# The last stage of an attention and expert kernel: half batches finished in a written order, late ones between early ones

## The chip, the cores and the metric

The kernel runs on one core of a Trainium2 chip. Its time is the device time of one execution in microseconds (us). The engines are PE (matrix products), DVE (vector), ACT (activations), POOL (GpSimd) and SP, which here only issues transfers. Each runs its own list of instructions in order, and they meet at semaphores.

## What is computed

Four blocks, each with a residual and a layer norm, over an input of 8 batches x 1024 tokens x 256 channels: causal attention, a gated mixer, an attention over the batches' axis, and a layer of experts. Only the end of the last block is touched:

```python
shared = _silu(gu[:, :Is]) * gu[:, Is:] @ shared_down_w
shared = shared * jax.nn.sigmoid(x @ shared_gate_w)
...
pos = jnp.take_along_axis(jnp.cumsum(onehot, axis=0) - 1, e_flat[:, None], axis=1)[:, 0]
slot = jnp.minimum(pos, CAPACITY)
...
y = out_e[e_flat, slot] * w_flat[:, None]
y = jnp.where((pos < CAPACITY)[:, None], y, jnp.zeros_like(y))
y = y.reshape(T, TOP_K, H).sum(axis=1)
return (y + shared).reshape(B, S, H)
...
x = _layernorm(x + _L1_ffn_ref(...), axis=-1)
```

Each token goes to 8 of 64 experts, and each expert takes the first 128 tokens that name it. Tokens further back find all experts full: they get the shared expert's output alone.

## The kernel before

The work is cut into 16 half batches ("halves", 0 to 15) of 512 tokens, 4 tiles of 128 tokens each. A routing stage has left in memory, for each half, the slots of its tokens, their weights, and one number, `least`: the smallest count of tokens that any expert held before this half. Where `least` is at least 128 (`CAP`) all experts are full, and the half needs no rows of the experts. With this input halves 0 to 4 need rows and halves 5 to 15 need none. The routing stage has also computed x plus the shared expert (`base`) of the even halves; the odd ones' is left to the last stage.

The last stage, `phase_finish`, has two jobs, which one list of steps interleaves.

- Shared expert of the 8 odd halves, one in a step (`s`): PE turns x, multiplies by the up and gate weights in four parts (`up`), and by the down weights (`down`); ACT takes tanh, DVE multiplies (`inner`, four times) and at last adds gate, product and x into `base` (`add_shared`, in the next step); SP stores `base` and loads the x of the step after.
- Finishing of all 16 halves (`f`, then `g`): SP loads `base` of the half into one of the `acc` buffers (`load_base`). POOL reads `least`, and where rows are needed gathers them with 32 indirect transfers into a `got` buffer, one for each tile and choice, waits for them, and raises `fetched`. DVE waits for `fetched`, reads `least` too (`fetched_rows`), adds the 32 weighted rows (`add_rows`, a quarter after each `inner` while shared steps last, all at once behind them) and takes mean and variance (`moments`). POOL then makes four small operations (`factors`), ACT scales and shifts (`norm`), SP stores the result.

Before, half n is finished in step n + 2 (`LAG = 2`), in the order 0 to 15: so the five halves with rows come in steps 2 to 6, and ten halves, 6 to 15, come after the last shared step. POOL works through fetch n, then `factors` of n - 1. There are two `got` buffers, four `acc` buffers, and two sets of means and factors; `fetched_rows` waits until `norm` of two halves back is done (`y_set`). POOL's list is a loop over two halves (`halves`), while DVE, ACT and SP have every step written out.

Of the kernel before, what the change touches and what calls it, by code (L numbers as in the profile page):

```python
# [10 lines left out]
ALU = mybir.AluOpType  # L11
# [2173 lines left out]

def phase_finish(nc, x_att, shared_gate_w, held, c_ident, slots_y, slot_d, weight_d, base_d, out):
# [7 lines left out]
    last = Half(B - 1, 1)  # L2194
    last_shared = Half(B // 2 - 1, 1)
    step = lambda n: Half(n // 2, n % 2)
    LAG = 2
    BUFS = 4

    def all_steps(eng, body):  # L2200


        for n in range(2 * B + LAG):
            body(step(n) if n < B else None, step(n - LAG) if n >= LAG else None, step(n - LAG - 1) if n > LAG else None)
        body(None, None, last)

    with ExitStack() as ctx:
# [20 lines left out]
        mean = [m.sb(f"mean{u}", [P, JT, 2]) for u in range(2)]  # L2228
        var, neg_rstd = m.sb("var", [P, JT]), m.sb("neg_rstd", [P, JT])
        rstd = [m.sb(f"rstd{u}", [P, JT]) for u in range(2)]  # L2230
        offset = [m.sb(f"offset{u}", [P, JT]) for u in range(2)]
        power, eps, minus = m.sb("power", [P, JT]), m.sb("eps", [P, JT]), m.sb("minus", [P, JT])
        beat, idle = m.sb("beat", [P, 1]), m.sb("idle", [P, 1])
# [14 lines left out]
        slot_set, weight_set = m.sem("slot_set"), m.sem("weight_set")  # L2248
        acc_in = m.sems("acc_in", BUFS)
        got_in = m.sems("got_in", 2)  # L2250
        beats = m.sem("beats")
        fetched = m.sem("fetched")
        acc_set = m.sem("acc_set")
# [9 lines left out]
        def _(sp):  # L2263
            sp.dma_start(ident[:, :], c_ident).then_inc(ident_in, 16)
            sp.dma_start(xin[0][:, :, :], xs[0, 1]).then_inc(x_in[0], 16)

            def load(s):
                sp.dma_start(xin[s.slot][:, :, :], xs[s.n, 1]).then_inc(x_in[s.slot], 16)

            load(Half(0, 1))  # L2270
            sp.dma_start(wg[:, :, :], shared_gate_w.rearrange("(k p) e -> p k e", p=P), allow_slow_non_contiguous=True).then_inc(const_in, 16)
# [6 lines left out]
            def load_base(f):  # L2278
                src = bases[f.n]
                if f.slot == 1:  # L2280
                    sp.wait_ge(base_out, 16 * (f.uses + 1))
                sp.dma_start(acc[f.n % BUFS][:, :, :], src).then_inc(acc_in[f.n % BUFS], 16)

            sp.dma_start(slots[:, :, :], slot_d.rearrange("n p k -> p n k")).then_inc(slots_in, 16)
            sp.dma_start(weights[:, :, :], weight_d.rearrange("n p k -> p n k")).then_inc(slots_in, 16)
            load_base(Half(0, 0))

            def body(s, f, g):
                if s is not None and s.n > 0:
                    store(s.plus(-1))  # L2290
                    if s.n != last_shared.n:
                        load(s.plus(1))
                    if s.n in (1, 2):
                        load_base(step(2 * s.n - 1))
                    if s.n == 1:
                        load_base(step(2))
                if g is not None:
                    dst = outs[g.uses, g.slot]
                    sp.wait_ge(y_set, g.n + 1)
                    sp.dma_start(dst, y[g.slot][:, :, :]).then_inc(y_out[g.slot], 16)  # L2300
                    if g.n + BUFS < 2 * B:
                        load_base(step(g.n + BUFS))
                if s is not None and s.n == last_shared.n:
                    store(s)

            all_steps(sp, body)
# [4 lines left out]
        def _(pool):  # L2311
            for u in range(2):
# [6 lines left out]
            pool.wait_ge(preset, 6)  # L2319

            def carry(after):

                at_least(pool, beats, after)
                pool.tensor_tensor(beat[:, :], idle[:, :], idle[:, :], ALU.add).then_inc(beats, 1)  # L2324

            pool.wait_ge(slots_in, 32)
            carry(0)

            def factors(f):
# [3 lines left out]
                pool.tensor_tensor(var[:, :], mean[f.slot][:, :, 1], eps[:, :], ALU.add).then_inc(norm_set, 1)  # L2333
                pool.wait_ge(norm_set, at + 1)
                pool.tensor_tensor(rstd[f.slot][:, :], var[:, :], power[:, :], ALU.pow).then_inc(norm_set, 1)  # L2335
                pool.wait_ge(norm_set, at + 2)
                pool.tensor_tensor(neg_rstd[:, :], rstd[f.slot][:, :], minus[:, :], ALU.mult).then_inc(norm_set, 1)  # L2337
                pool.wait_ge(norm_set, at + 3)
                pool.tensor_tensor(offset[f.slot][:, :], mean[f.slot][:, :, 0], neg_rstd[:, :], ALU.mult).then_inc(norm_set, 1)  # L2339

            def body(f, more):
                least = pool.value_load(slots[0:1, f.n, JK:JK + 1], min_val=0, max_val=N)  # L2342

                with pool.If(least < CAP):  # L2344
                    pool.tensor_copy(slot_i[f.slot][:, :], slots[:, f.n, 0:JK]).then_inc(slot_set, 1)
                    pool.wait_ge(slot_set, f.n + 1)
                    carry(f.n + 1)
                    for i in range(JK):
                        pool.indirect_dma_start(  # L2349
                            got[f.slot][:, i, :], None, slots_y,  # L2350
                            bass.IndirectOffsetOnAxis(ap=slot_i[f.slot][:, i:i + 1], axis=0),
                            bounds_check=E * CAP - 1, oob_is_err=False).then_inc(got_in[f.slot], 16)
                    pool.wait_ge(got_in[f.slot], 16 * JK * (f.uses + 1))
                pool.sem_inc(fetched, 1)
                if number(f) > 0:
# [248 lines left out]
```

## Time and profile before

| | |
|---|---|
| median of 3 runs | 3102.75 us (3100.82 to 3103.5) |
| the profiled execution | 3105.84 us, span 3104.4 us |
| busy share of the span | PE 78%, DVE 70%, POOL 50%, ACT 38% |
| the last stage | from 2766.16 us, where POOL's first operation starts, to the end: 338.2 us |

The span is what the profiler records from the first instruction to the last. The shares are over all stages, and say little of the last one: its limits are read from its own stretch.

### The profile page before, as it was taken

Reading aid. Unit: us, or ns where it says so; the run is one execution under the profiler, and the core shown is the slowest. Engines: PE = TensorE matmul, PEld = TensorE weight load, DVE = VectorE, ACT = ScalarE, POOL = GpSimd, SP = SyncE. Lnnn points to the kernel's source line nnn. Section 1 sums busy time; section 2 is a strip of 40 time slices with the busy share of each in tenths; the row PEclk is TensorE's granted clock in tenths of the full one; section 3 lists DMA queues with packets and bytes.
Section 4 is the critical chain, followed back from the end, with each engine's and each line's share of the span. In section 5 each row is a group of like instructions: output and inputs, shape, how many; then the busy total and the mean of one; then the engine's idle time right before and its main releaser. Section 6 shows DMA issues by size and latency. Waiting matters only on the chain. (4 is left out here: it accounts for less than half of the span.)

```text
span 3104.4 us, 48980 instructions
## 1 busy us (share of the span) xinstructions
PE 2429.8 (78%) x13688; PEld 1423.6 (46%) x13688; DVE 2171.4 (70%) x3983; ACT 1184.8 (38%) x2079; POOL 1563.5 (50%) x2146
## 2 busy tenths in 40 slices
PE   7887699999999999778876777776468880888644
PEld 4554244444344444256654655554245550755322
DVE  5777588778778788346661999999959990224544
ACT  2333166666666666645552222222111110531103
POOL 6777233333333333323330487788707775247762
PEclk9888699999999999989997999888579995989777
DMA  4554623333333333132225011111024322964215
GB/s 132 182 169 149 160 79 110 99 95 108 92 106 104 93 110 89 37 99 81 81 68 198 27 41 41 41 41 37 31 78 139 105 62 77 362 222 141 63 35 163
DMA packets 294293, 321.82 MB, mean 104 GB/s; under 512 B 56675, under 2 KB 242009, under 8 KB 292054
## 3 DMA queue, kind: packets, MB, share of 16 engines
q1 hardware_dynamic: 272854, 285.47, 29.9%
q0 software_dynamic: 21248, 33.95, 3.5%
q8 instruction: 102, 1.67, 0.2%
q14 instruction: 89, 0.73, 0.1%
HBM read 220.37 MB, written 122.69 MB: 111 GB/s over the span
## 5 line engine op out<-in xcount | busy, mean ns | idle before, releaser
L788 DVE TENSOR_REDUCE att_neg<-att_ps_ring 128x1 f32<-128x512 f32 (+3 forms) x1216 | 745.4, 656 | 190.3 <-PE att_ps_ring L690 154.8
L757 ACT ACTIVATE att_probs<-att_ps_t 128x1024 f32<-128x1024 f32 (+3 forms) x768 | 582.4, 808 | 367.3 <-PE att_ps_t L707 362.5
L687 PE MATMUL att_ps_ring<-att_K,att_Q 96*128 96x512 bf16 (+3 forms) x1536 | 456.8, 339 | 31.6 <-DMA att_V<-v_aug 29.8
L707 PE MATMUL att_ps_t<-att_Q,att_K 99*128 99x512 bf16 (+3 forms) x1536 | 359.0, 329 | 18.9 <-issue 11.3
L721 PE MATMUL att_ps_o<-att_probs,att_V 128*32 128x512 f32 (+3 forms) x3072 | 331.6, 504 | 1.7 <-POOL att_probs L664 1.0
L663 POOL TENSOR_TENSOR att_beat<-att_idle 128x1 f32<-128x1 f32 x512 | 100.6, 196 | 416.7 <-ACT att_probs L757 416.3
L687 PEld LDWEIGHTS att_ps_ring<-att_K,att_Q 96*128 96x128 bf16 x1536 | 146.7, 99 | 340.0 <-DVE att_neg L788 225.1
L1309 POOL TENSOR_TENSOR ax_pv<-ax_v,ax_pr 128x2048 f32<-128x2048 f32 x60 | 221.0, 3683 | 14.8 <-DVE ax_o L1576 12.5
L1796 POOL DMA_INDIRECT slots_x<-rt_to_send,rt_to_slot x160 | 188.1, 1176 | 50.7 <-issue 50.7
L664 POOL TENSOR_SCALAR_AFFINE_SELECT att_probs<-att_probs 128x256 f32<-128x256 f32 x512 | 208.8, 408 | 0.2
L690 PE MATMUL att_ps_ring<-att_mask_q,att_identb 128*128 128x128 bf16 x1024 | 206.3, 226 | 0.0
L2349 POOL DMA_INDIRECT fin_got<-slots_y,fin_slot_i x160 | 162.9, 1018 | 49.8 <-issue 49.8
L2386 PE MATMUL fin_ps_h<-fin_xT,shr_wgu 128*128 128x512 f32 x256 | 125.8, 644 | 78.9 <-DVE fin_hid L2474 78.9
L652 POOL TENSOR_TENSOR att_y_sb<-att_o_sb,att_inv_wide 128x512 f32<-128x512 f32 x64 | 80.0, 1271 | 210.9 <-DMA att_inv_wide<-inv_d 210.9
L707 PEld LDWEIGHTS att_ps_t<-att_Q,att_K 99*128 99x128 bf16 x1536 | 129.5, 98 | 122.0 <-ACT att_probs L757 28.0
L1525 DVE TENSOR_TENSOR ax_prod<-ax_ps_q,ax_kd 128x2048 f32<-128x2048 f32 x64 | 145.3, 2281 | 33.4 <-ACT ax_kd L1468 31.5
L1373 PE MATMUL ax_ps_in<-ax_wi,ax_xT 128*128 128x256 f32 x512 | 145.9, 417 | 6.1 <-DMA ax_bias_rows<-ax_bias_part 6.1
L1312 POOL TENSOR_TENSOR ax_pv<-ax_pv 128x1024 f32<-128x1024 f32 x60 | 147.3, 2455 | 4.7
L1533 DVE TENSOR_REDUCE ax_sc<-ax_prod 128x128 f32<-128x2048 f32 x64 | 145.7, 2277 | 0.0
L1855 PE MATMUL rt_ps_h<-rt_xT,shr_wgu 128*128 128x512 f32 x256 | 128.7, 656 | 19.6 <-DVE rt_hid L2004 19.6
L256 PE MATMUL qkv_ps_qk<-qkv_w,qkv_xT 128*128 128x512 f32 x256 | 127.8, 657 | 0.7 <-ACT qkv_xT L341 0.7
L1407 PE MATMUL ax_ps_oo<-ax_wo,ax_oT 128*128 128x256 f32 x256 | 94.9, 505 | 41.3 <-ACT ax_oT L1482 41.3
(251 smaller groups left out, 4636.8 us busy)
## 6 DMA issues: line engine op xcount, KB each, us to landing
q_parts<-qkv_parts SPq DMA_DIRECT2D x64, 384.0 KB, 3.6
att_Q<-q_parts SPq DMA_DIRECT2D x192, 128.0 KB, 2.7
att_K<-q_parts SPq DMA_DIRECT2D x192, 128.0 KB, 2.7
v_aug<-qkv_va SPq DMA_DIRECT2D x16, 1024.0 KB, 6.6
att_V<-v_aug SPq DMA_DIRECT2D x32, 512.0 KB, 4.5
att_inv_wide<-inv_d SPq DMA_DIRECT2D x32, 512.0 KB
ex_wgu<-fn_expert_gate_up_w_dram SPq DMA_DIRECT2D x64, 256.0 KB, 4.1
qkv_xin<-in_L_attn_x_dram SPq DMA_DIRECT2D x16, 512.0 KB, 6.7
```

Source lines behind the costliest of these rows:

```text
L664: pool.affine_select(on_diagonal, on_diagonal, [[0, 2], [1, P]], ALU.is_ge, zero, base=0, channel_multiplier=-1).then_inc(kept, 1)
L687: mm = pe.matmul(bank[:, at * w:(at + 1) * w], Q[s.slot][0:KROWS, j, i * P:(i + 1) * P], K[s.slot][0:KROWS, j, HALF * c:HALF * c + w], sta ...
L690: mm = pe.matmul(bank[:, (at + 1) * w - P:(at + 1) * w], identb[:, :], mask_q[:, :], start=False, stop=True)
L707: mm = pe.matmul(ps_t[:, hp, x, 0:w], K[s.slot][0:KROWS + SPLITS, j, kt * P:(kt + 1) * P], Q[s.slot][0:KROWS + SPLITS, j, q0:q0 + w], star ...
L721: mm = pe.matmul(ps_o[2 * D * j:2 * D * (j + 1), q0 - HALF * c:HALF], V[s.slot][:, kt, 2 * D * j:2 * D * (j + 1)], probs[:, a % BUFS, j, 0 ...
L757: act.activation(probs[:, a % BUFS, 2 * hp:2 * hp + 2, 0:w], ps_t[:, hp, :, 0:w], ACT.Exp, scale=SCALE).then_inc(exp_done, 1)
L788: dve.tensor_reduce(neg[:, c, :].rearrange("p (j i) -> p j i", i=KT)[:, heads.start:heads.stop, i], bank[:, 0:len(heads) * w].rearrange("p ...
L1309: pool.tensor_tensor(pv[k % 2][:, :, :, :], v[s.slot][:, :, :].rearrange("p s (h d) -> p s h d", d=D), pr[s.slot][:, t, :, :].unsqueeze(3) ...
L1312: pool.tensor_tensor(pv[k % 2][:, 0:S1 // 2, :, :], pv[k % 2][:, 0:S1 // 2, :, :], pv[k % 2][:, S1 // 2:S1, :, :], ALU.add).then_inc(pv_se ...
L1373: pe.matmul(bank, xT[of.slot][:, t, c, :], wi[:, c, f0:f1], start=(c == 0), stop=False)
L1796: pool.indirect_dma_start(slots_x, bass.IndirectOffsetOnAxis(ap=to_slot[s.slot][:, i:i + 1], axis=0), to_send[s.slot][:, i // TOPK, :], No ...
L2349: pool.indirect_dma_start(got[f.slot][:, i, :], None, slots_y, bass.IndirectOffsetOnAxis(ap=slot_i[f.slot][:, i:i + 1], axis=0), bounds_ch ...
```

## The change

`ORDER` lists the halves in the order of the steps: 6, 8, 0, 10, 2, 12, 4, 14 beside the eight shared steps, then 1, 5, 3, 7, 9, 11, 13, 15. Half `ORDER[n]` is added and measured in step n itself, without a lag, and normed in step n + 2. A third `got` buffer and a fifth `acc` buffer are there, three sets of means and factors, and a semaphore of its own for each step's gather, weights and sums. POOL's `factors` run two steps behind instead of one, its list is written out for all 16 steps, and a gather waits until the sums three steps back are measured. `fetched_rows` waits for the `norm` of three steps back. The bases of the first five places are loaded at the start of the stage; `slots` is loaded ahead of x. The last `add_shared` stands ahead of `moments` of its step.

```diff
-    LAG = 2
-    BUFS = 4
...
-        for n in range(2 * B + LAG):
-            body(step(n) if n < B else None, step(n - LAG) if n >= LAG else None, step(n - LAG - 1) if n > LAG else None)
-        body(None, None, last)
+    ORDER = (6, 8, 0, 10, 2, 12, 4, 14, 1, 5, 3, 7, 9, 11, 13, 15)
+    STEPS = 2 * B
+    BUFS = 5
+    GOTS = 3
+    places = [Place(n, half) for n, half in enumerate(ORDER)]
...
+        for n in range(STEPS + 2):
+            body(Half(n // 2, n % 2) if n < B else None, places[n] if n < STEPS else None, places[n - 2] if n > 1 else None)
...
-        got = [m.sb(f"got{u}", [P, JK, C]) for u in range(2)]
+        got = [m.sb(f"got{u}", [P, JK, C]) for u in range(GOTS)]
...
+            def body(f):
+                least = pool.value_load(slots[0:1, f.half, JK:JK + 1], min_val=0, max_val=N)
+
+                with pool.If(least < CAP):
+                    at_least(pool, stat_set, 2 * JT * (f.n - GOTS + 1))
+                    pool.tensor_copy(slot_i[f.slot][:, :], slots[:, f.half, 0:JK]).then_inc(slot_set[f.n], 1)
...
+                    pool.wait_ge(got_in[f.n], 16 * JK)
+                pool.sem_inc(fetched, 1)
...
-                if number(f) > 0:
-                    factors(f.plus(-1))
-
-            halves(pool, B, body)
-            factors(last)
...
+            for n in range(STEPS + 2):
+                if n < STEPS:
+                    body(places[n])
+                if n > 1:
+                    factors(places[n - 2])
...
-                at_least(dve, y_set, f.n - 1)
+                at_least(dve, y_set, f.n - 2)
...
+                if s is not None and s.n == last_shared.n:
+                    add_shared(s)
                 if f is not None:
                     moments(f)
-                if s is not None and s.n == last_shared.n:
-                    add_shared(s)
```

How it moves the instructions shows on two engines. POOL's list before, from the gather of half 1 on (`fin_got1` is the second row buffer, `COMPARE_AND_BRANCH` jumps over the gather where `least` is 128 or more):

```order
L2342 TENSOR_LOAD fin_slots
L2342 ISA x2
L2344 COMPARE_AND_BRANCH
L2345 COPY fin_slot_i1<-fin_slots 128x32
L2324 TENSOR_TENSOR fin_beat<-fin_idle 128x1
L2349 DMA fin_got1<-slots_y,fin_slot_i1 128x256 x32
L2344 UNCONDITIONAL_BRANCH
L2333 TENSOR_TENSOR fin_var<-fin_mean0,fin_eps 128x4
L2335 TENSOR_TENSOR fin_rstd0<-fin_var,fin_power 128x4
L2337 TENSOR_TENSOR fin_neg_rstd<-fin_rstd0,fin_minus 128x4
L2339 TENSOR_TENSOR fin_offset0<-fin_mean0,fin_neg_rstd 128x4
```

Behind every gather stands one `factors`, and then the next gather. POOL's list in the change, from the end of the first `factors` (of place 0, half 6) through step 3 (half 10, whose gather is jumped over):

```order
L2354 TENSOR_TENSOR fin_offset0<-fin_mean0,fin_neg_rstd 128x4
L2329 TENSOR_LOAD fin_slots
L2329 ISA x2
L2331 COMPARE_AND_BRANCH
L2333 COPY fin_slot_i1<-fin_slots 128x32
L2323 TENSOR_TENSOR fin_beat<-fin_idle 128x1
L2337 DMA fin_got0<-slots_y,fin_slot_i1 128x256 x32
L2331 UNCONDITIONAL_BRANCH
L2348 TENSOR_TENSOR fin_var<-fin_mean1,fin_eps 128x4
L2350 TENSOR_TENSOR fin_rstd1<-fin_var,fin_power 128x4
L2352 TENSOR_TENSOR fin_neg_rstd<-fin_rstd1,fin_minus 128x4
L2354 TENSOR_TENSOR fin_offset1<-fin_mean1,fin_neg_rstd 128x4
```

Between two gathers that run, there now stand two `factors` and one gather that is jumped over. SP's list before, from the start of the stage:

```order
L2264 DMA fin_ident<-c_ident 128x128
L2265 DMA fin_xin<-x_att 128x4x256
L2268 DMA fin_xin<-x_att 128x4x256
L2271 DMA fin_wg<-in_L_ffn_shared_gate_w_dram 128x2x1
L2284 DMA fin_slots<-slot_d 128x16x33
L2285 DMA fin_weights<-weight_d 128x16x32
L2282 DMA fin_acc<-base 128x4x256
L2276 DMA base<-fin_base 128x4x256
L2268 DMA fin_xin<-x_att 128x4x256
```

And in the change:

```order
L2269 DMA fin_ident<-c_ident 128x128
L2270 DMA fin_slots<-slot_d 128x16x33
L2271 DMA fin_xin<-x_att 128x4x256
L2272 DMA fin_wg<-in_L_ffn_shared_gate_w_dram 128x2x1
L2275 DMA fin_xin<-x_att 128x4x256
L2288 DMA fin_weights<-weight_d 128x16x32
L2285 DMA fin_acc<-base 128x4x256 x5
L2280 DMA base<-fin_base 128x4x256
L2275 DMA fin_xin<-x_att 128x4x256
```

The slots moved ahead of both loads of x, and four more loads of `base` stand ahead of the first store.

## Rows read from the trace of the kernel before

**Rows 1.** Busy time by stretch, last stage: whole, two inside, tail (columns first).

```profile
core 0: us, PE busy (x) PEld busy (x) DVE busy (x) ACT busy (x) POOL busy (x), PEclk, DMA share, GB/s
2766.20:3104.40 338.20, 203.03 (x704) 124.39 (x704) 153.82 (x454) 61.72 (x120) 206.77 (x241) 0.80 0.35 102
2832.00:2857.00 25.00, 23.55 (x90) 14.72 (x89) 22.52 (x62) 3.65 (x7) 19.52 (x19) 1.00 0.47 144
2897.00:2920.00 23.00, 6.12 (x20) 2.76 (x18) 0.00 (x0) 2.28 (x4) 16.31 (x17) 0.74 0.22 63
3061.70:3104.40 42.70, 0.00 (x0) 0.00 (x0) 18.33 (x101) 20.73 (x40) 16.05 (x40) 0.54 0.74 234
```

**Rows 2.** Waits of the last stage: who, for whom, total, times, longest.

```profile
DVE fin_pulse L2495 <- issue: 81.1, 4, 23.1
```

**Rows 3.** Timeline of POOL: start, us, what, count, idle before and releaser.

```profile
2766.16 13.79 POOL L2314 MEMSET fin_got<- 128x8192 f32 x2 [7.83 <-POOLq L91]
...
2781.20 0.21 POOL L2345 COPY fin_slot_i<-fin_slots 128x32 int32<-128x32 int32 x1 [0.83 <-issue]
...
2826.71 0.21 POOL L2345 COPY fin_slot_i<-fin_slots 128x32 int32<-128x32 int32 x1 [2.81 <-DMA fin_got<-slots_y,fin_slot_i]
...
2871.97 0.20 POOL L2333 TENSOR_TENSOR fin_var<-fin_mean,fin_eps 128x4 f32<-128x4 f32 x1 [1.90 <-DMA fin_got<-slots_y,fin_slot_i]
...
2873.91 0.32 POOL L2339 TENSOR_TENSOR fin_offset<-fin_mean,fin_neg_rstd 128x4 f32<-128x4 f32 x1
2874.86 0.29 POOL L2345 COPY fin_slot_i<-fin_slots 128x32 int32 x1 [0.63 <-issue]
```

**Rows 4.** The same view, last fetch.

```profile
2970.84 0.42 POOL L2345 COPY fin_slot_i<-fin_slots 128x32 int32 x1 [0.91 <-issue]
...
3015.49 0.20 POOL L2333 TENSOR_TENSOR fin_var<-fin_mean,fin_eps 128x4 f32<-128x4 f32 x1 [1.54 <-DMA fin_got<-slots_y,fin_slot_i]
```

**Rows 5.** Chain that ended last, around a step without rows on POOL.

```profile
3017.34 0.27 POOL fin_offset L2339
...
3018.27 0.04 POOLq L2332
```

**Rows 6.** The same chain in the tail: POOL's next step, DVE behind a branch.

```profile
3068.87 0.17 POOL fin_offset L2339
...
3070.43 0.36 issue
...
3093.53 0.47 issue
```

**Rows 7.** Timeline of PE: two shared steps, and one after a wait.

```profile
2799.39 7.07 PE L2395 MATMUL fin_ps_d<-shr_wd,fin_hid 128*128 128x256 f32 x32
...
2824.12 7.07 PE L2395 MATMUL fin_ps_d<-shr_wd,fin_hid 128*128 128x256 f32 x32
...
2925.90 6.74 PE L2386 MATMUL fin_ps_h<-fin_xT,shr_wgu 128*128 128x512 f32 x8 [22.10 <-DVE fin_hid L2474]
```

**Rows 8.** Timeline of DVE: a step whose rows came late.

```profile
2920.01 0.06 DVE L2495 MEMSET fin_pulse<- 128x1 f32 x1 [23.09 <-issue]
...
2935.41 3.37 DVE L2508 SCALAR_TENSOR_TENSOR fin_acc<-fin_got,fin_weight,fin_acc 128x256 f32<-128x256 f32 x8
...
2940.36 0.28 DVE L2521 BATCH_NORM_AGGREGATE fin_mean<-fin_stat 128x2 f32<-128x6 f32 x3
```

**Rows 9.** Timeline of all engines: the last half batch.

```profile
3092.88 0.06 DVE L2495 MEMSET fin_pulse<- 128x1 f32 x1 [1.22 <-ACT fin_y L2442]
...
3095.55 0.28 DVE L2521 BATCH_NORM_AGGREGATE fin_mean<-fin_stat 128x2 f32<-128x6 f32 x3
...
3097.78 2.07 ACT L2442 ACTIVATE fin_y<-fin_acc,fin_offset,fin_rstd 128x256 f32<-128x256 f32 x4 [1.98 <-POOL fin_offset L2339]
```

**Rows 10.** DMA issues of the stage: KB each, median us to landing.

```profile
fin_slots<-slot_d SPq DMA_DIRECT2D x1, 264.0 KB, 6.4
...
fin_ident<-c_ident SPq DMA_DIRECT2D x1, 64.0 KB, 1.7
```

More of the change, by code:

```diff
@@ L2183, in _, with __init__ @@
             laps(dve, body)
+class Place:
+    def __init__(self, n, half):
+        self.n, self.half = n, half
+        self.slot = n % 2
 def phase_finish(nc, x_att, shared_gate_w, held, c_ident, slots_y, slot_d, weight_d, base_d, out):
@@ L2278, in load_base @@
             def load_base(f):
[L2279 to L2284, printed above, removed]
+                if f.half % 2 == 1:
+                    sp.wait_ge(base_out, 16 * (f.half // 2 + 1))
+                sp.dma_start(acc[f.n % BUFS][:, :, :], bases[f.half]).then_inc(acc_in[f.n % BUFS], 16)
+            load(Half(0, 1))
             sp.dma_start(weights[:, :, :], weight_d.rearrange("n p k -> p n k")).then_inc(slots_in, 16)
-            load_base(Half(0, 0))
+            for n in range(BUFS):
+                load_base(places[n])
             def body(s, f, g):
@@ L2292, in body @@
                         load(s.plus(1))
[L2293 to L2296, printed above, removed]
+                if f is not None and f.n == B:
+                    store(last_shared)
                 if g is not None:
-                    dst = outs[g.uses, g.slot]
+                    dst = outs[g.half // 2, g.half % 2]
                     sp.wait_ge(y_set, g.n + 1)
                     sp.dma_start(dst, y[g.slot][:, :, :]).then_inc(y_out[g.slot], 16)
-                    if g.n + BUFS < 2 * B:
-                        load_base(step(g.n + BUFS))
-                if s is not None and s.n == last_shared.n:
-                    store(s)
-            all_steps(sp, body)
+                    if g.n + BUFS < STEPS:
+                        load_base(places[g.n + BUFS])
+            all_steps(body)
             for u in range(2):
@@ L2311, in _ @@
         def _(pool):
-            for u in range(2):
+            for u in range(GOTS):
                 pool.memset(got[u][:, :, :], 0.0).then_inc(preset, 1)
@@ L2318, in _, with carry @@
             pool.memset(minus[:, :], -1.0).then_inc(preset, 1)
[L2319 to L2324, printed above, removed]
+            pool.wait_ge(preset, GOTS + 4)
+            def carry(n):
+                pool.tensor_tensor(beat[:, n:n + 1], idle[:, :], idle[:, :], ALU.add)
             pool.wait_ge(slots_in, 32)
-            carry(0)
+            carry(STEPS)
+            def body(f):
[3 more added lines that the diff above has]
+                    pool.tensor_copy(slot_i[f.slot][:, :], slots[:, f.half, 0:JK]).then_inc(slot_set[f.n], 1)
+                    pool.wait_ge(slot_set[f.n], 1)
+                    carry(f.n)
+                    for i in range(JK):
+                        pool.indirect_dma_start(
+                            got[f.n % GOTS][:, i, :], None, slots_y,
+                            bass.IndirectOffsetOnAxis(ap=slot_i[f.slot][:, i:i + 1], axis=0),
+                            bounds_check=E * CAP - 1, oob_is_err=False).then_inc(got_in[f.n], 16)
+                    pool.wait_ge(got_in[f.n], 16 * JK)
+                pool.sem_inc(fetched, 1)
             def factors(f):
@@ L2332, in factors @@
                 pool.wait_ge(stat_set, 2 * JT * (f.n + 1))
-                pool.tensor_tensor(var[:, :], mean[f.slot][:, :, 1], eps[:, :], ALU.add).then_inc(norm_set, 1)
+                pool.tensor_tensor(var[:, :], mean[f.n % 3][:, :, 1], eps[:, :], ALU.add).then_inc(norm_set, 1)
                 pool.wait_ge(norm_set, at + 1)
-                pool.tensor_tensor(rstd[f.slot][:, :], var[:, :], power[:, :], ALU.pow).then_inc(norm_set, 1)
+                pool.tensor_tensor(rstd[f.n % 3][:, :], var[:, :], power[:, :], ALU.pow).then_inc(norm_set, 1)
                 pool.wait_ge(norm_set, at + 2)
-                pool.tensor_tensor(neg_rstd[:, :], rstd[f.slot][:, :], minus[:, :], ALU.mult).then_inc(norm_set, 1)
+                pool.tensor_tensor(neg_rstd[:, :], rstd[f.n % 3][:, :], minus[:, :], ALU.mult).then_inc(norm_set, 1)
                 pool.wait_ge(norm_set, at + 3)
[L2339 to L2354, printed above, removed]
-                if number(f) > 0:
-                    factors(f.plus(-1))
-            halves(pool, B, body)
-            factors(last)
+                pool.tensor_tensor(offset[f.n % 3][:, :], mean[f.n % 3][:, :, 0], neg_rstd[:, :], ALU.mult).then_inc(norm_set, 1)
+            for n in range(STEPS + 2):
[3 more added lines that the diff above has]
+                    factors(places[n - 2])
         @block.tensor
```

50 lines of the change are left out of this document (23 added, 27 removed).

## The prediction

> **What bounds the kernel now.** I read the stage by stretches first. The last stage takes 338.2 us, and no engine is busy for more than 207 of it; in its last 42.7 us PE does nothing and DVE, ACT and POOL are each busy for less than half [rows 1]. So both parts wait on something. The waits name the first: four times DVE's marker ahead of the added rows stands idle, 81.1 us in all, up to 23.1 us at a time [rows 2]. "Issue" as releaser means that no engine's operation ended just then; the code names the wait, `fetched`, which POOL raises behind each gather. POOL's timeline confirms it: the first gather starts at 2781.20, the second at 2826.71, and from there one follows the other with a `factors` between, until the fifth has landed at 3015.4 [rows 3, 4]. That is a chain on POOL without a gap, and in it lies the first limit of the stage: five gathers in a row.
>
> The second limit is what stands behind the chain. The fifth half is added and the last shared step made until about 3061.7; then ten halves without rows are finished alone. The last half's measuring ends at 3095.83 (3095.55 + 0.28) [rows 9]. There the wait of DVE is for ACT, which waits for POOL, which waits for DVE: a ring, in which `y_set` lets only two halves be under way. While the gathers ran, all three had time to spare.
>
> **The change, step by step.** The change doesn't shorten the gathers. It gives the engines the halves without rows while a gather runs, and so shortens what is left behind the fifth. So I follow POOL to the landing of the fifth gather and then count.
>
> *Start.* Two row buffers are cleared in 13.79 us, 6.9 each [rows 3]; a third puts the first gather from 2781.20 to 2788.1. Two steps without rows now stand ahead of it on POOL. Such a step (read `least`, jump) takes from 0.66 us (3017.61 to 3018.27, right behind a `factors`) [rows 5] to 1.39 us (3069.04 to 3070.43) [rows 6]. I take 1.0, the middle, since both kinds of place occur: the gather starts at 2790.1.
>
> *Five gathers.* From the copy of the slots to the next operation a gather takes 45.26 us (2826.71 to 2871.97) [rows 3] and 44.65 (2970.84 to 3015.49) [rows 4]; 45.0 each, 225.0. DVE adds rows and PE multiplies beside them in both kernels, so nothing speaks for another duration.
>
> *Between gathers,* four times: two `factors` instead of one, 2.26 us each by 2871.97 to 2874.23 (2873.91 + 0.32) and 2.2 taken, one step without rows, 1.0, and the 0.65 us to the next copy (0.63 measured) [rows 3]. That is 6.05 us, against 2.9 before (2871.97 to 2874.86); four times, 24.2. `factors` must not wait for DVE here: their halves were measured a step or two earlier.
>
> *Landing of the fifth gather:* 2790.1 + 225.0 + 24.2 = 3039.3. That is 24 us later than 3015.4 before: the price of the change.
>
> *Do PE and DVE keep up?* Two steps must fit in a gather and its gap, 51.05 us. A step that nothing delays takes 24.73 us (down product 2799.39 to 2824.12) [rows 7], two 49.5. The 32 added rows don't lengthen it: in the 25 us of step 2 DVE was busy for 22.5 and PE for 23.6 at a granted clock of 1.00 [rows 1]. In the long waits before, the clock fell to 0.74 [rows 1], and the first product behind one took 6.74 us [rows 7]; these waits go, so that cost goes too. The third buffer lets a gather start while the rows of two earlier places are still being used, and POOL waits for DVE only if DVE falls back by a whole step. At the start DVE waits 6.9 us longer for the cleared buffers and x stands behind the slots, which land in 6.4 us [rows 10]; step 2 has its product at 2831.2 before (2824.12 + 7.07) [rows 7], and the first rows now come at 2835.1, so the first 2 to 3 us are covered, and what is over costs nothing unless it grows to most of a step.
>
> *SP's list.* Each step still issues its store, then the next x, then the result and a `base`; the first five bases are in flight before any store. By the last shared step all odd bases of the places 8 to 12 were stored steps ago, and nothing queues behind them. I cost this at nothing; its cover is the gathers. If it were gone, a step would wait for a load of 512 KB.
>
> *Behind the fifth gather.* DVE adds 32 rows alone: 0.9 us to start, four times 3.37, and 1.86 of `moments` (a quarter of the rows ends at 2935.41 + 3.37, the statistics at 2940.36 + 0.28) [rows 8], with joints 16.5: 3055.8. Five halves are left (7, 9, 11, 13, 15), all without rows. For each DVE needs from its marker to the end of the statistics 2.95 us (3092.88 to 3095.83) [rows 9]. The ring took 3.4 us a half before (3061.7 to 3095.83 is 34.1 for ten); with three halves under way instead of two it asks two thirds of that, 2.3, so DVE sets the pace: 5 x 2.95 = 14.8, to 3070.6. POOL asks more where a step to jump over stands beside `factors`, but of the last five `factors` only three have one ahead of them, and the five places give 0.3 us each to lose. From the last statistics to the end of the span it is 8.6 us as before (3095.83 to 3104.4) [rows 9].
>
> **The sum.** 3070.6 + 8.6 = 3079.2 of span, 25.2 less than 3104.4. The profiled execution took 3105.84, 1.4 more than its span; the sum gives 3080.6 for it. It lies 3.1 above the median of the runs, 3102.75, so for the median I forecast 3077.5, rounded 3078: 0.8% faster.
>
> **A rule against it.** POOL's loop over two halves becomes a list of 16 steps with jumps over 32 transfers. In the trace DVE's list is already written out, and the idle time behind its jump over the added rows is 0.47 us at most in the chain [rows 6]. The Trainium skill, Runtime: NRT & Kernel Launch, section Instruction fetch mechanics, says that a taken branch whose target isn't in the loaded window must wait for a transfer of the code. By rows alone, as a mechanism of this kernel: six jumps are taken ahead of the fifth gather's landing (places 0, 1, 3, 5, 7, 9). The 0.66 to 1.39 us of a step without rows hold such a jump already; were it to cost 1.7 on top, the shortest landing of a transfer in the stage [rows 10], six add 10 us. The sum is 3078 by the rows on POOL, and 3088 with jumps at that price. By the page's rule it would be the second.
>
> **Rivals.**
> - *Jumps that wait for code:* 10 us of the gain go, 3088. For it: POOL's written-out list is not in this trace. Against: the 0.47 on DVE, behind a jump over as many operations [rows 6]. 0.08.
> - *Other costs on POOL's chain.* Steps without rows at 1.39 (6 x 0.39 = 2.3), gathers 2 us longer (10), a half in the tail at 3.4 (2.3): 6 to 15 us of the gain go where they meet. 3084 to 3093. 0.11.
> - *More gain.* Steps without rows at 0.66 (2 us) and gathers at 44.65 (1.8) give 3074; what lies below takes something no row shows. 3069 to 3074. 0.07.
> - *No gain.* The third buffer, the written order and the deeper ring do what they say, but each gather takes 5 us longer, since more bases and results move beside it: 5 x 5 = 25, the whole gain. 3103. Against: the issue of the 32 transfers fills the 45 us on POOL, not their landing, which comes 1.5 to 2.8 us behind [rows 3, 4]. 0.06.
> - *Slower: PE falls to its lower clock and sets the pace.* The last gather must wait for `moments` of place 7. Step 2 gets its rows near 2835; with P us for two steps that place is measured near 2835 + 3P, and 48 us of `factors` and gather follow: a landing at 2883 + 3P. The gain is gone where that is 3064.5, at P = 60.5, against the 49.5 worked out. If all of PE's steps took twice as long (1.2 instead of 2.4 GHz granted), P would be 99 and the time some 3218; at 64 it is 3113. For it: the granted clock of 0.74 while steps stood still. Against: 1.00 where they followed each other [rows 1]. 0.06.
> - The forecast itself, 3074 to 3084: 0.62.
>
> Together that is 0.88 for faster by over 0.2% (6 us, about what a measurement of this kernel can tell from no change), 0.06 within it, 0.06 slower. The range from 3069 to 3094 holds the forecast, more gain and the two that cost a part of it, and leaves out the last two cases.
>
> **What will show it.** Right: five gathers that start near 2790, 2841, 2892, 2943 and 2994; the last landing near 3039; DVE's long idle times shrunk to a few us while shared steps last; five halves behind the last added rows at about 3 us. Wrong in its sum: gaps between gathers far from 6 us, a step without rows on POOL over 1.4 us, a gather over 46 us. Wrong as a whole: PE's granted clock below 1 through the shared steps with pairs over 55 us, or POOL waiting for DVE's statistics ahead of a gather.

## The result and the profile after

The changed kernel took 3080.5 us (median of 5 runs, 3077.11 to 3085.68), the kernel before 3103.5 us beside it (5 runs): a ratio of 0.9918, 95% interval 0.9906 to 0.9931. The forecast was 3078.

The profiled execution took 3077.11 us, with a span of 3075.6. That is 28.8 us less than the span before, but not all of it is the change's: POOL's first operation of the last stage starts at 2760.70 instead of 2766.16, and ahead of it both kernels run the same code. Over the profiled executions of all kernels below, that start lies between 2757.2 and 2773.5. So I compare the stage alone, from that operation to the end: **314.9 us instead of 338.2, 23.3 less**; the medians differ by 23.0. The prediction had 313.0. A stage time comes from one profiled execution of each kernel. Its chain repeats well: in the one experiment that leaves everything up to the last landing as it is, that landing comes 272.1 us behind the stage's start, against 271.7 here. The ratios of whole times, with intervals of about 0.002 (6 us) to either side, are too coarse for steps of a few us; for those I go by the traces.

Busy time by stretch, cut at POOL's copies of the slots, answers to [rows 1]; the stretches shown are the gather of place 4, that of place 10, and the tail:

```profile
core 0: us, PE busy (x) PEld busy (x) DVE busy (x) ACT busy (x) POOL busy (x), PEclk, DMA share, GB/s
...
2836.15:2886.30 50.15, 47.58 (x176) 29.34 (x176) 30.87 (x84) 11.34 (x23) 36.61 (x42) 1.00 0.35 104
...
2987.44:3032.38 44.94, 0.00 (x0) 0.00 (x0) 12.46 (x43) 1.79 (x4) 33.57 (x35) 0.50 0.19 50
3032.38:3075.60 43.22, 0.00 (x0) 0.00 (x0) 24.63 (x95) 16.59 (x32) 14.02 (x32) 0.50 0.42 135
```

While rows are fetched beside the shared steps, PE is now busy for 47.6 of 50.2 us at a granted clock of 1.00; before, the clock fell to 0.74 in the waits [rows 1]. The stretch of the fifth gather has no PE work left, and DVE is busy for 12.5 us of it. Behind the last landing stand 43.2 us. Before it was 88.9 (3104.4 less 3015.49 [rows 4]).

POOL's timeline answers to [rows 3, 4]; the fourth row ends the first gap between gathers:

```profile
2760.70 20.65 POOL L2314 MEMSET fin_got<- 128x8192 f32 x3 [7.82 <-POOLq L91]
...
2785.60 0.21 POOL L2333 COPY fin_slot_i<-fin_slots 128x32 int32<-128x32 int32 x1 [3.83 <-issue]
...
2830.38 0.20 POOL L2348 TENSOR_TENSOR fin_var<-fin_mean,fin_eps 128x4 f32<-128x4 f32 x1 [2.06 <-DMA fin_got<-slots_y,fin_slot_i]
...
2836.15 0.21 POOL L2333 COPY fin_slot_i<-fin_slots 128x32 int32<-128x32 int32 x1 [0.44 <-issue]
...
3032.38 0.20 POOL L2348 TENSOR_TENSOR fin_var<-fin_mean,fin_eps 128x4 f32<-128x4 f32 x1 [1.52 <-DMA fin_got<-slots_y,fin_slot_i]
```

The chain of five gathers is there, from 2785.60 to 3032.38, 24.9 to 271.7 us behind the stage's start. Before, it ended at 249.3. So the chain lands 22.4 us later, and what stands behind it is 45.7 us shorter: that is the gain.

DVE's marker ahead of the last rows, and the statistics of that half and of the last one (answering to [rows 8, 9]):

```profile
3032.36 0.06 DVE L2496 MEMSET fin_pulse<- 128x1 f32 x1 [31.20 <-POOLq L2342]
...
3048.50 0.28 DVE L2522 BATCH_NORM_AGGREGATE fin_mean<-fin_stat 128x2 f32<-128x6 f32 x3
...
3063.80 0.28 DVE L2522 BATCH_NORM_AGGREGATE fin_mean<-fin_stat 128x2 f32<-128x6 f32 x3
```

The waits of the same marker, and of ACT for POOL's factors (who, for whom, total, times, longest), beside [rows 2]:

```profile
ACT fin_y L2443 <- POOL fin_offset L2354: 78.2, 9, 45.4
...
DVE fin_pulse L2496 <- POOLq L2342: 35.6, 2, 31.2
```

Of the 81.1 us in four waits [rows 2], 31.2 are left in one place, ahead of the fifth rows, and 0.5 to 4.4 ahead of each of the other four. The long wait is new in kind: all shared steps are done, and DVE has nothing it is allowed to do until the fifth gather has landed, while five halves without rows stand behind it in the order. ACT's longest wait, 45.4 us, lies there too, since the `factors` of places 8 and 9 stand behind the fifth gather in POOL's list.

Ahead of that gather POOL makes the `factors` of place 7, for which it needs DVE's statistics. Here is when these were done, and when POOL took them up:

```profile
2977.17 0.28 DVE L2522 BATCH_NORM_AGGREGATE fin_mean<-fin_stat 128x2 f32<-128x6 f32 x3
...
2984.62 0.40 POOL L2348 TENSOR_TENSOR fin_var<-fin_mean,fin_eps 128x4 f32<-128x4 f32 x1 [0.52 <-issue]
```

They had been ready for 7.2 us. So it is POOL that runs late here, and DVE has time to spare.

### The profile page after: what moved, and what is told of

Read it like the earlier page. It is cut to its first block and busy times, and to the rows that moved or that the text cites. A ratio compares the mean times of both kernels' runs of the same rounds, so it can differ in the third digit from the quotient of the medians.

```text
span 3075.6 us, 48892 instructions
## 1 busy us (share of the span) xinstructions
PE 2416.5 (79%) x13688; PEld 1418.9 (46%) x13688; DVE 2173.5 (71%) x3977; ACT 1184.8 (39%) x2079; POOL 1575.2 (51%) x2146
## 5 line engine op out<-in xcount | busy, mean ns | idle before, releaser
L1796 POOL DMA_INDIRECT slots_x<-rt_to_send,rt_to_slot x160 | 188.9, 1180 | 49.8 <-issue 49.8
L2337 POOL DMA_INDIRECT fin_got<-slots_y,fin_slot_i x160 | 163.1, 1019 | 49.8 <-issue 49.8
L2178 DVE SCALAR_TENSOR_TENSOR ex_act_g<-ex_th,ex_ps_h 128x128 f32<-128x128 f32 x64 | 18.4, 288 | 147.3 <-ACT ex_th L2165 147.3
```

The lines of the kernel that those rows point to most:

```text
L1796: pool.indirect_dma_start(slots_x, bass.IndirectOffsetOnAxis(ap=to_slot[s.slot][:, i:i + 1], axis=0), to_send[s.slot][:, i // TOPK, :], No ...
L2337: pool.indirect_dma_start(got[f.n % GOTS][:, i, :], None, slots_y, bass.IndirectOffsetOnAxis(ap=slot_i[f.slot][:, i:i + 1], axis=0), bound ...
```

## The experiments

*Theory A* is the prediction's: POOL's chain of gathers sets the end, and the gain is what the order moves from behind the chain to beside it. *Theory B:* the gain is in the deeper ring and the third buffer, not in the alternation. *Theory C:* PE and DVE now set the pace of a pair of places, and the chain only keeps up. The 7.2 us above speak against C already. Stage times are counted as above, from POOL's clearing of the first row buffer; landings and starts likewise. Four kernels come first.

**Two buffers, taken by place.** Edit:

```diff
-    GOTS = 3
+    GOTS = 2
```

> One size changed: two row buffers, taken in turn by place, so that all five gathers (places 2, 4, 6, 8, 10) get the same one. If POOL's chain of gathers bounds the stage (theory A): a gather must now wait for the statistics of the rows before it, so a pair of places takes the gather (45 us) and the rest of DVE's step behind it (some 21 us), 66 to 68 us instead of 50.4; the last landing goes from 272 us to some 325 us behind the stage's start, and the stage from 315 us to 360 to 372 us, slower than the kernel before. If the gain came from the deeper ring of results and from what lies behind the last gather alone (theory B): the waits between gathers don't matter much, the stage stays under 325 us.

Measured: ratio to before 1.0112 (1.0086 to 1.0137), stage 376.6 us, last landing at 333.3. POOL's copies for its first two gathers:

```profile
2806.16 0.21 POOL L2333 COPY fin_slot_i<-fin_slots 128x32 int32<-128x32 int32 x1 [18.50 <-DVE fin_mean L2522]
...
2871.75 0.21 POOL L2333 COPY fin_slot_i<-fin_slots 128x32 int32<-128x32 int32 x1 [15.36 <-DVE fin_mean L2522]
```

Gathers now wait for DVE's statistics, a pair of places takes 61.0 to 65.6 us, and all the gain and more is gone. The stage is 4.6 us over A's range, since the first gather too waits, 18.5 us for the statistics of place 0, which I hadn't counted. B falls as far as it says that waits between gathers don't matter.

**Two buffers, taken by gather.** Edit:

```diff
-    GOTS = 3
+    GOTS = 2
...
-                    at_least(pool, stat_set, 2 * JT * (f.n - GOTS + 1))
+                    at_least(pool, stat_set, 2 * JT * (f.n if f.n % 2 else f.n - 3))
...
-                            got[f.n % GOTS][:, i, :], None, slots_y,
+                            got[f.n // 2 % GOTS][:, i, :], None, slots_y,
```

> Two row buffers again, but taken in turn by gather (places 2, 6, 10 the one, 4, 8 the other), which is right for the places that have rows here. Theory A: no gather waits for DVE, and the chain starts one cleared buffer (6.9 us) earlier: first gather 18 us behind the stage's start instead of 24.9, last landing 265 instead of 272, stage 308 instead of 315, ratio to before about 0.990. Theory C (PE and DVE set the pace of a pair, the chain only keeps up with it): they start earlier too but their pairs stay at 50.8 us, so the last gather waits for the statistics of place 7 by a few us and the gain is under 3 us. Theory B, in which the third buffer is part of the gain: slower than 315 us.

Measured: 0.9911 (0.9891 to 0.9931), stage 307.6 us. First copy and last landing, on a start of 2770.27:

```profile
2788.24 0.21 POOL L2333 COPY fin_slot_i<-fin_slots 128x32 int32<-128x32 int32 x1 [3.77 <-issue]
...
3034.65 0.20 POOL L2348 TENSOR_TENSOR fin_var<-fin_mean,fin_eps 128x4 f32<-128x4 f32 x1 [1.48 <-DMA fin_got<-slots_y,fin_slot_i]
```

The chain starts at 18.0 and lands at 264.4, 7.3 us earlier than in the change, and the stage is 7.3 us shorter. The chain's start goes through to the end one for one, as A says. The whole time doesn't show it: 0.9911 and the change's 0.9918 lie within each other's intervals. The third buffer, for this order, is a cost of 6.9 us and no gain: what the kernel needs is that two gathers in a row don't share a buffer.

**DVE clears one of the two.** The kernel with two buffers taken by gather, with `dve.memset(got[0][:, :, :], 0.0)` at the head of DVE's list and only `got[1]` cleared by POOL.

> As the kernel with two buffers by gather, and DVE clears one of the two while POOL clears the other. Theory A: the chain can start as soon as the counts have landed (some 10 us behind the stage's start) and two jumps are made: first gather 12 to 15 us behind the start instead of 18, the stage 302 to 305 us. Theory C: the pairs of PE and DVE (50.8 us) are now behind the chain, the last gather waits for place 7, and the stage stays at 306 us or more.

Measured: 0.9886 (0.9866 to 0.9906), stage 307.5 us, last landing at 264.3. The copies for the first gather and the last:

```profile
2782.76 0.21 POOL L2331 COPY fin_slot_i<-fin_slots 128x32 int32<-128x32 int32 x1 [6.93 <-issue]
...
2985.40 0.49 POOL L2331 COPY fin_slot_i<-fin_slots 128x32 int32<-128x32 int32 x1 [0.32 <-issue]
```

This run doesn't tell A from C: the chain began at 16.7, only 1.3 us earlier than with two clears, because 6.93 us went by in the counts and jumps of places 0 and 1, against 3.77. A had expected a start at 12 to 15. The lead was lost again in the second gather, 46.5 us long. The last gather's copy follows on what stands before it within 0.32 us and waits for no statistics, which speaks against C. The stage took 2.5 us more than A allowed; the counts and jumps at the start are the suspects, to which later runs go.

**Rows first.** Edit:

```diff
-    ORDER = (6, 8, 0, 10, 2, 12, 4, 14, 1, 5, 3, 7, 9, 11, 13, 15)
+    ORDER = (0, 2, 4, 6, 8, 10, 12, 14, 1, 3, 5, 7, 9, 11, 13, 15)
```

> The fixed order without alternation: the even halves first, 0, 2, 4, 6 and so on, then the odd ones, so that the five halves with rows stand at places 0, 1, 2, 8 and 9; buffers, ring and written-out lists stay. Theory A: steps 0, 1 and 2 each wait for their gather (45 to 50 us a step), POOL then stands still until DVE has come near place 8, the fifth gather lands 340 to 360 us behind the stage's start, and the stage takes 375 to 405 us. Theory B (the ring and the list behind the last gather are the gain): the stage stays under 335 us.

Measured: 1.0145 (1.0121 to 1.0169), stage 384.6 us, last landing at 338.1. What POOL waits for between the third gather and the fourth (two of its four waits of 15.4 to 21.5 us, then the fourth gather):

```profile
2986.77 0.20 POOL L2348 TENSOR_TENSOR fin_var<-fin_mean,fin_eps 128x4 f32<-128x4 f32 x1 [21.51 <-DVE fin_mean L2522]
...
3010.11 0.20 POOL L2348 TENSOR_TENSOR fin_var<-fin_mean,fin_eps 128x4 f32<-128x4 f32 x1 [21.50 <-DVE fin_mean L2522]
...
3012.74 0.21 POOL L2333 COPY fin_slot_i<-fin_slots 128x32 int32<-128x32 int32 x1 [0.78 <-issue]
```

With the same buffers, ring and lists, the order alone makes 70 us. B is refuted. A's landing was 2 us too late, its stage within the range.

**A ring of two again, in the tail.** Edit:

```diff
-                at_least(dve, y_set, f.n - 2)
+                at_least(dve, y_set, f.n - (1 if f.n > 10 else 2))
```

> One wait put back: from place 11 on a half may begin only when the result of the half two places ahead is made (two halves under way instead of three). If the ring asks what it asked before, 3.4 us a half, the five halves take 17 to 18 us instead of 15.3, and the stage is 2 to 3 us longer. If DVE's own work sets the pace there (3.06 us a half) and the ring has time to spare at two as well, nothing changes. If the ring was the main gain: 10 us or more.

Measured: 0.9936 (0.9916 to 0.9956), stage 317.3 us. DVE's marker of a half, the statistics of the half with rows and of the last:

```profile
3056.64 0.28 DVE L2522 BATCH_NORM_AGGREGATE fin_mean<-fin_stat 128x2 f32<-128x6 f32 x3
...
3061.11 0.06 DVE L2496 MEMSET fin_pulse<- 128x1 f32 x1 [1.32 <-ACT fin_y L2443]
...
3074.01 0.28 DVE L2522 BATCH_NORM_AGGREGATE fin_mean<-fin_stat 128x2 f32<-128x6 f32 x3
```

The five halves take 17.4 us (3056.64 to 3074.01) instead of 15.3, and the marker waits for ACT again, as before the change [rows 9]. So the deeper ring is worth 2 us of the 23 in the tail, and the first expectation was the right one; the ratio alone, with an interval that overlaps the change's, wouldn't show it.

**No jumps.** POOL neither reads the counts of the halves 5 to 15 nor has code for their rows, so the kernel leaves out that they could have some. On POOL:

```diff
             def body(f):
+                if f.half > 4:
+                    pool.sem_inc(fetched, 1)
+                    return
```

> POOL doesn't read the counts of the halves 5 to 15 and has no code to fetch their rows; it only raises the mark for DVE. This leaves out that these halves could have rows. Theory A with cheap jumps: a step without rows costs 0.5 to 1.0 us, so the first gather starts 2 to 3 us earlier and each gap shrinks by 0.5 us: 4 to 5 us less. If jumps that wait for code were a large part: the 5.2 to 5.8 us between gathers fall to 4.5 or less and the stage is 8 us or more shorter. Theory C: the start comes earlier, but the stage is shorter by less than 2 us.

Measured: 0.9907 (0.9887 to 0.9926), stage 309.2 us, on a start of 2770.90. First copy, and the first gap:

```profile
2792.98 0.21 POOL L2336 COPY fin_slot_i<-fin_slots 128x32 int32<-128x32 int32 x1 [1.01 <-issue]
...
2837.73 0.20 POOL L2351 TENSOR_TENSOR fin_var<-fin_mean,fin_eps 128x4 f32<-128x4 f32 x1 [2.12 <-DMA fin_got<-slots_y,fin_slot_i]
...
2842.69 0.21 POOL L2336 COPY fin_slot_i<-fin_slots 128x32 int32<-128x32 int32 x1 [0.35 <-issue]
```

The gather starts 2.8 us earlier, at 22.1 (the read of a count goes with its jump), so two skipped places cost 1.4 us each there. The gaps are 5.0 us instead of 5.5 in the mean, so one between `factors` costs 0.5. All six come to 4.8 us; the five gathers took 0.9 less as well. The landing is 5.7 us earlier and so is the stage's end, between the two expectations and again one for one.

**Factors split between POOL and DVE.** DVE makes `var` and a negated mean; POOL keeps two operations:

```diff
-                pool.tensor_tensor(var[:, :], mean[f.n % 3][:, :, 1], eps[:, :], ALU.add).then_inc(norm_set, 1)
...
-                pool.tensor_tensor(neg_rstd[:, :], rstd[f.n % 3][:, :], minus[:, :], ALU.mult).then_inc(norm_set, 1)
...
+                dve.tensor_scalar(var[f.n % 3][:, :], mean[f.n % 3][:, :, 1], 1.0, EPS, ALU.mult, ALU.add).then_inc(ready, 1)
+                dve.tensor_scalar(neg_mean[f.n % 3][:, :], mean[f.n % 3][:, :, 0], -1.0, 0.0, ALU.mult, ALU.add).then_inc(ready, 1)
```

> Two of the four operations of the factors go from POOL to DVE. Theory A: each gap between gathers loses two times 1.1 us, 3.3 instead of 5.5, so the last landing would come 8.8 us earlier; DVE's pair grows by some 0.7 us, and if its statistics of place 7 come later than the last gather could start, POOL waits there for up to 5 us. In the tail a half costs 0.3 us more. Stage 306 to 312 us. Theory C: the whole saving turns into that wait, stage 314 us or more.

Measured: 0.9908 (0.9887 to 0.9929), stage 309.1 us, last landing at 266.4. The first gap:

```profile
2834.97 1.04 POOL L2349 TENSOR_TENSOR fin_rstd<-fin_var,fin_power 128x4 f32<-128x4 f32 x1 [2.11 <-DMA fin_got<-slots_y,fin_slot_i]
2836.10 0.47 POOL L2351 TENSOR_TENSOR fin_offset<-fin_neg_mean,fin_rstd 128x4 f32<-128x4 f32 x1
2837.69 1.01 POOL L2349 TENSOR_TENSOR fin_rstd<-fin_var,fin_power 128x4 f32<-128x4 f32 x1 [1.13 <-issue]
```

And all of POOL's waits from the first gather to the last one's copy, none of them for DVE:

```profile
POOL fin_got L2338 <- issue: 40.2, 128, 0.7
POOL fin_rstd L2349 <- DMA fin_got<-slots_y,fin_slot_i: 7.6, 4, 2.4
POOL fin_slot_i L2334 <- issue: 5.3, 5, 3.9
POOL fin_rstd L2349 <- issue: 4.3, 4, 1.5
```

The first gap is 4.45 us and the mean of the four 4.3, not 3.3: the power alone takes 1.04 of the 2.2, so the two operations taken away were worth 0.6 a time, not 1.1. The landing is 5.3 us earlier, the stage 5.8 shorter. The pitch of the chain, 49.2 us from copy to copy, is now below two shared steps (49.5 [rows 7]), and still POOL doesn't wait for statistics: what it needs of place 7 was ready 4.1 us ahead of its use (2981.17 and 2985.25). C doesn't hold here.

**The fifth gather last.** If 31 us of DVE stand idle ahead of the last rows, the five halves behind them should fill it. The order puts half 3 last; there are nine sets of means and factors, eight `acc` buffers, and POOL makes the factors of places 8 to 14 while DVE adds the last rows, and those of place 7 between two parts of the last gather:

```diff
-    ORDER = (6, 8, 0, 10, 2, 12, 4, 14, 1, 5, 3, 7, 9, 11, 13, 15)
+    ORDER = (6, 8, 0, 10, 2, 12, 4, 14, 1, 5, 7, 9, 11, 13, 15, 3)
...
+    ROWS = (2, 2, 0, 2, 1, 2, 0, 2, 1, 2, 2, 2, 2, 2, 2, 0)
...
+            for u in range(1, GOTS):
+                dve.memset(got[u][:, :, :], 0.0).then_inc(preset, 1)
```

> The fifth half with rows (half 3) goes to the last place; the five halves that stood behind it are measured while its gather runs, and their factors and results are made while DVE adds its rows (nine sets of means and factors, eight accumulators, the row buffers by gather, DVE clears two of the three). Theory A: the five halves' 15.3 us leave the path, and the chain starts some 10 us earlier; the last landing 258 to 262 us behind the stage's start, behind it the added rows (16.4 us) and the end (11.5 us): stage 286 to 292 us, ratio to before 0.983 to 0.985. Theory C: shared steps end no earlier than 240 us behind the start, the five halves and the last rows behind them, stage 300 us or more.

Measured: 0.9899 (0.9879 to 0.9920), stage 307.1 us. Only 7.8 less than the change, where 23 to 29 were expected. Three rows of POOL tell why, the beat at the start and the copies for its first gather and its last:

```profile
2785.34 0.19 POOL L2325 TENSOR_TENSOR fin_beat<-fin_idle 128x1 f32<-128x1 f32 x1 [10.22 <-DVE fin_got L2480]
2790.51 0.21 POOL L2335 COPY fin_slot_i<-fin_slots 128x32 int32<-128x32 int32 x1 [4.98 <-issue]
...
3000.59 0.21 POOL L2335 COPY fin_slot_i<-fin_slots 128x32 int32<-128x32 int32 x1 [9.69 <-issue]
```

POOL waited 10.2 us for DVE's two clears, of which the first gather needs none: `preset` counts them all. That was a wait of my own making. And ahead of the last gather 9.69 us pass in which nothing runs on POOL. There the counts of places 9 to 14 are read and six jumps are made one after the other.

**The same without jumps** (POOL's edit as in the run above), to see whether these are the 9.69 us:

> The kernel with the fifth gathered half last, in which POOL doesn't read the counts of the halves 5 to 15 and has no code to fetch their rows. This leaves out that these halves could have rows. If the 4.98 us ahead of its first gather and the 9.69 us ahead of its last one were jumps over such code: both fall to about 1 us, the last landing comes 13 to 15 us earlier (265 us behind the stage's start instead of 279), and the stage takes 291 to 296 us instead of 307. If the 9.69 us were a wait for DVE (statistics or buffers) under a wrong name: they stay, and the stage is shorter by less than 5 us.

Measured: 0.9843 (0.9827 to 0.9859), stage 290.7 us. The same copies:

```profile
2784.58 0.21 POOL L2338 COPY fin_slot_i<-fin_slots 128x32 int32<-128x32 int32 x1 [1.02 <-issue]
...
2981.63 0.50 POOL L2338 COPY fin_slot_i<-fin_slots 128x32 int32<-128x32 int32 x1 [0.82 <-issue]
```

4.98 became 1.02, and 9.69 became 0.82: six places without rows in a row cost 8.9 us, 1.5 each in the mean, against 0.5 for one that stands between `factors`. The stage is 16.4 us shorter, a little more than expected; what is left beside these two places, 3.6 us, lies in the gaps and gathers between.

The mean hides how uneven they are. Three pieces of the chain of the kernel with the jumps, inside its 9.69 us (L2333 is the jump over place 13's transfers, L2348 raises `fetched` and waits for nothing):

```profile
2995.70 0.04 POOLq L2333
2995.74 3.26 issue
2999.01 0.02 POOLq L2348
```

Behind the six jumps there stand 0.11, 0.40, 0.11, 0.81, 3.26 and 0.12 us; a read of a count takes some 0.5 us each time. So where the jump is cheap, the read is most of what a place without rows costs, and a few single jumps cost far more. In the change the six stand at 0.38, 1.55, 0.38, 0.37, 0.12 and 0.11 us. In the kernel in which DVE clears one of two buffers, 4.64 of the 6.93 us stand behind the second jump.

**Fewer jumps, no wait for the landing.** This kernel computes all of it again, with one jump for places 0 and 1 and one for 9 to 14 (DVE makes the smallest of their counts first). POOL clears one buffer and waits for that alone, and after issuing a gather goes on; DVE waits for the rows itself:

```diff
-                dve.wait_ge(fetched, f.n + 1)
...
+                        dve.wait_ge(got_in[f.n], 16 * JK)
...
-                    pool.wait_ge(got_in[f.n], 16 * JK)
-                pool.sem_inc(fetched, 1)
...
+            group(*EARLY)
...
+                    group(*LATE)
```

> As the kernel with the fifth gathered half last, with the jumps kept but one for places 0 and 1 and one for places 9 to 14, POOL clearing one buffer and waiting only for that, and POOL going on when a gather is issued while DVE itself waits for the rows. Theory A (the chain on POOL bounds the stage): first gather 13 to 15 us behind the start; from gather to gather 48.7 us instead of 50.4; the last landing at 256 to 262 us; behind it 16.4 us of added rows and 11.5 us of end: stage 284 to 290 us, ratio to before 0.982 to 0.985. Theory C (PE and DVE): the shared steps end at 219 us, step 8 at 236, the six halves at 254, so the last rows can't be added before that: 282 us at the least, and more if DVE's clears delay its first step; a stage over 292 us would mean that something on DVE or POOL's tail now sets the end.

Measured: **0.9828 (0.9811 to 0.9846), 3046.02 us** (median of 5; before 3101.71 beside it), stage 285.2 us. POOL's first two copies, its last, and DVE's first operation on the last rows:

```profile
2773.72 0.21 POOL L2362 COPY fin_slot_i<-fin_slots 128x32 int32<-128x32 int32 x1 [6.79 <-issue]
...
2821.46 0.21 POOL L2362 COPY fin_slot_i<-fin_slots 128x32 int32<-128x32 int32 x1 [0.45 <-issue]
...
2968.28 0.41 POOL L2362 COPY fin_slot_i<-fin_slots 128x32 int32<-128x32 int32 x1 [4.56 <-issue]
```

```profile
3005.18 0.06 DVE L2540 MEMSET fin_pulse<- 128x1 f32 x1 [7.17 <-DMA fin_acc<-base]
3014.99 0.24 DVE L2548 COPY fin_weight<-fin_weights 128x32 f32<-128x32 f32 x1 [9.76 <-DMA fin_got<-slots_y,fin_slot_i]
```

The first gather starts at 16.5 us, later than expected: 5.56 of its 6.79 us stand behind the one jump. From copy to copy it is 47.7 us, twice 48.5, and 49.8 with the jump over six places in it, instead of 50.4; the last rows are there at 257.8 us. DVE stands idle for 17 us ahead of them, the first 7.2 of it for half 3's `base`, which came earlier than the rows: POOL's chain is the bound even here, as A expected. By its median this is the fastest of the kernels, 1.7% below the kernel before, about twice the change's gain; its interval overlaps that of the run without jumps just above, which leaves work out. The jumps still cost: 6.79 and 4.56 us, with 5.56 and 2.81 of it behind one jump each, so fewer jumps didn't take away the longest waits. Several things were changed at once in this kernel, and what each was worth wasn't measured.

## Why the prediction came out as it did, step by step

- *The mechanism* held: the chain of gathers bounds the stage, and earlier starts (two buffers), shorter gaps and fewer jumps went to the end nearly one for one. The forecast of 25.2 us gained for the stage stands against 23.3. The steps that make the difference are three small ones and one larger, and that they add up to so little is partly luck: the sum has the gaps 2.2 us too long and the end 2.9 us too short. That the time of the whole kernel came out so near is partly luck too, as the stage's start alone varies by 16 us.
- *Start:* 23.9 us behind the stage's start predicted, 24.9 measured. The clearing was 20.65 as worked out; two places without rows cost 1.4 each, not 1.0, with 1.55 us behind one jump.
- *Gathers:* 225.0 predicted, 224.7 measured (44.78 to 45.17). The rival with 5 us more for each had no part in it.
- *Gaps:* 24.2 predicted, 22.0 measured (5.2 to 5.8 each). A place without rows costs 0.5 here, not 1.0, about what its read takes.
- *Landing:* 273.1 predicted, 271.7 measured. The price of the change, 24 us, was 22.4.
- *PE and DVE:* of three down products in a row, the second starts 24.4 us behind the first and the third 50.8, about the chain's pitch (50.2 to 50.8 from copy to copy):

```profile
2845.96 7.17 PE L2396 MATMUL fin_ps_d<-shr_wd,fin_hid 128*128 128x256 f32 x32 [0.78 <-DVE fin_hid L2475]
...
2870.34 7.07 PE L2396 MATMUL fin_ps_d<-shr_wd,fin_hid 128*128 128x256 f32 x32
...
2896.80 3.50 PE L2396 MATMUL fin_ps_d<-shr_wd,fin_hid 128*128 128x256 f32 x15 [0.78 <-DVE fin_hid L2475]
```

  The granted clock was 1.00 in the first three stretches from copy to copy, and 0.89 in the fourth, in which the shared steps end. The slower rival (pairs of over 60 us) had nothing behind it. The third buffer, to which the prediction gave a part in this, has none: with two by gather POOL waits no more, and the 6.9 us are saved.
- *SP's list at nothing:* no wait of DVE for a `base` shows in the stage.
- *Behind the fifth gather:* 16.5 us predicted, 16.4 measured (3032.36 to 3048.78).
- *Five halves:* 14.8 predicted, 15.3 measured, 3.06 each. That the ring of three leaves the pace to DVE, where two asked for 3.4, was shown by the run with two: 3.5.
- *The end* is the step that missed: 8.6 us from the last statistics predicted, "as before", 11.5 measured. ACT's last norm takes 2.08 us and starts 1.96 behind the statistics, no later than before [rows 9]. SP's last waits, first of before, then of after, show what came on top:

```profile
SPq L2308 <- DMA out_dram<-fin_y: 2.5, 1, 2.5
...
SPq L2207 <- PEq L2207: 0.2, 1, 0.2
```

```profile
SPq L2213 <- PEq L2213: 2.8, 1, 2.8
SPq L2308 <- DMA out_dram<-fin_y: 2.6, 1, 2.6
```

  The leaving of the block, at which all engines meet, took 2.8 us instead of 0.2. It is 2.8 in all eight kernels whose SP loads its bases for five `acc` buffers, 1.1 in the first two with the fifth gather last, and 1.9 in the last kernel. So it goes with the program, not with the time of the work; what exactly is late there stays open.
- *The rule on jumps.* I gave it 0.08, with six jumps at 1.7 us on top. In the change six places without rows came to 4.8 us in all, which the 6 x 1.0 of the sum covered, though neither kind of place cost 1.0. But waits behind single jumps are there, 1.55 us in the change and up to 5.56 in the other kernels, and where they fall wasn't foreseen. DVE's 0.47 us behind a jump [rows 6] was the wrong witness for them. The Trainium skill, Runtime: NRT & Kernel Launch, section Instruction fetch mechanics, says that a taken branch out of the loaded code must wait for a transfer of it. That the long waits stand behind a jump, ahead of an instruction that waits for nothing, and went when the jumps went, agrees with it; that they wait for code wasn't measured by itself.

## What to carry to other kernels

Find the chain that can't be shortened and count what stands behind its end; work that doesn't need the chain belongs beside it, also beside its last link. A buffer is worth its clearing only if two users in a row would share one without it; count by users, not by places. What stood on this chain, clears, small operations, reads of counts and jumps, went through to the end nearly one for one, so it should be moved off it first. And look at single jumps, not at their mean.

## What the runs showed of the hardware

- A place without rows on POOL (its count read, 32 indirect transfers jumped over) has no one price: 0.5 us between `factors`, 1.4 each at the change's start, 1.5 each in the mean when six follow one another (9.69 us against 0.82). The read takes some 0.5 us; behind the jump stand 0.1 to 0.4 us as a rule, and 0.81 to 5.56 behind single ones. The two longest came where POOL starts right behind the landing of the weights (6.93 us with two jumps, 6.79 with one). No run starts there without jumps, so whether the landing has a part in it stays open.
- Clearing 128 x 8192 numbers takes 6.93 us on POOL. On DVE it takes 6.88, both beside POOL's clear and alone, as the two clears of DVE in the kernel with the fifth gather last show. The Trainium skill, SBUF — State Buffer, section Who interferes with whom, says that a DVE instruction that reads at most one operand there, outside its two-port modes, doesn't contend with GpSimd. These times agree.
- A power of 128 x 4 numbers on POOL takes 1.01 to 1.25 us in the change, each of the other three operations of `factors` 0.20 to 0.49.
